# One-hot tables of a count build: a block takes the right table of its first tile from the block ahead of it

### What is the reference?

```python
# x: (1250, 1024); src, dst, edge_weight: (21250,), ordered by dst
W = zeros((1024, 1024)).at[dst, src].add(edge_weight)   # indices past 1023 are dropped
x = x + layernorm(x) @ W.T + L0_gnn_bias
x = x + moe_ffn(layernorm(x))                           # encoder, 8 experts, top 2, decoder, layernorm
deg = segment_sum(1, dst);  dinv = rsqrt(deg)
h = layernorm(x) @ L1_gnn_W
x = x + relu(segment_sum(h[src] * (dinv[src] * dinv[dst])[:, None], dst) + L1_gnn_b)
x = x + quantised_gated_ffn(layernorm(x))
```

### What does the change do?

From the second narrow block on, the first tile of a block is not given a right table again: TensorE reads the one that the block ahead holds in its last slot (slot 3 of the other parity), and only the left table is made. Six small operations behind the first block (`shared_tables`) work out for each block whether its first tile is the last one of the block ahead; if so `lo` moves on by one and a third table entry names the shared tile, otherwise that entry names the empty record behind the last tile, whose left table is all zeros. The front of a block has one fresh tile in place of two. Before VectorE overwrites the last slot it waits until TensorE is through the front of the block that reads it.

```diff
--- before.py
+++ after.py
@@ -28,6 +28,7 @@
 BLOCKS = 40
 WIDE = 2
 BANDS = D // WIN + WIDE
+NARROW = BANDS - WIDE
 CHUNKS = 10
 WCH = D // 128
 KD = D // 128
@@ -131,7 +132,8 @@
             zeros = sb(nc, scratch, "zeros", [P, 128], BF16)
             eye = sb(nc, scratch, "eye", [128, 96 + 128], BF16)
             iota_h = sb(nc, scratch, "iota_h", [128, BLOCKS * WIN], F16)
-            table = sb(nc, scratch, "table", [1, BANDS, 2], I32)
+            table = sb(nc, scratch, "table", [1, BANDS, 3], I32)
+            meeting = sb(nc, scratch, "meeting", [1, 4, NARROW - 1])
             left = [sb(nc, scratch, "left", [P, HOTS, 128], BF16),
                     nc.alloc_sbuf_tensor_at("left_odd", [P, ENDS, 128], BF16, offset=turned_at)]
             right = [sb(nc, scratch, "right", [P, HOTS, N], BF16),
@@ -247,13 +249,12 @@
         rstd_ready = sems(nc, ctx, *(f"rstd_ready{k}" for k in range(1, 5)))
         LAST = PAIRS - 1
         LOADS, LATER, EARLY = 14, 3, 4
-        NARROW = BANDS - WIDE
 
         def block_range(eng, registers, b):
 
-            eng.load(registers, table[0:1, bass.ds(b, 1), :])
-            return (eng.snap(registers[0], min_val=0, max_val=ET - ENDS - 1),
-                    eng.snap(registers[1], min_val=ENDS + 1, max_val=ET))
+            eng.load(registers, table[0:1, bass.ds(b, 1), 0:len(registers)])
+            limits = ((0, ET - ENDS), (ENDS + 1, ET), (0, ET))
+            return [eng.snap(r, min_val=low, max_val=high) for r, (low, high) in zip(registers, limits)]
 
         def pairs(eng, prologue, body):
 
@@ -442,7 +443,7 @@
         def _(dve):
             link = Steps(dve, dve_link, 0)
             dve.memset(zeros[:, :], 0.0).then_inc(coef_ready, 1)
-            dve.memset(record[:, ET, 0:2], -1.0)
+            dve.memset(record[:, ET, :], -1.0)
             dve.memset(coef[:, 0:ET, 3], 1.0).then_inc(coef_ready, 1)
 
 
@@ -492,25 +493,39 @@
             link(dve.tensor_tensor(rest[:, 1], rest[:, 0], coef[:, 0:ET, 0], ALU.subtract))
             dve.tensor_copy(coef[:, 0:ET, 1], rest[:, 1]).then_inc(coef_ready, 1)
             dve.wait_ge(bounds_turned, 2)
-            dve.tensor_copy(table[:, :, :].rearrange("a b k -> a k b"),
+            dve.tensor_copy(table[:, :, 0:2].rearrange("a b k -> a k b"),
                             TP[1][0:1, 0:2 * BANDS].rearrange("a (k b) -> a k b", k=2)).then_inc(table_ready, 1)
             dve.wait_ge(table_ready, 1)
             dve.wait_ge(coef_ready, 4)
             dve.wait_ge(cols_ready, 2)
 
-            bounds = [dve.alloc_register(n) for n in ("made_lo", "made_hi")]
+            bounds = [dve.alloc_register(n) for n in ("made_lo", "made_hi", "made_shared")]
             made = dve.alloc_register("middles_made")
             dve.reg_mov(made, 0)
 
-            def one_hots(b, odd, slot, t):
-
-
-                dve.scalar_tensor_tensor(
+            def shared_tables():
+
+                now, apart, same, index = (meeting[:, k, :] for k in range(4))
+                link(dve.tensor_copy(now, TP[1][0:1, 1:NARROW]))
+                link(dve.tensor_tensor(apart, TP[1][0:1, BANDS:BANDS + NARROW - 1], now, ALU.subtract))
+                link(dve.tensor_scalar(same, apart, 1.0, None, ALU.is_equal))
+                dve.tensor_tensor(table[:, 1:NARROW, 0], now, same, ALU.add)
+                link(dve.scalar_tensor_tensor(index, now, float(-ET), same, ALU.add, ALU.mult))
+                dve.tensor_scalar(table[:, 1:NARROW, 2], index, float(ET), None, ALU.add).then_inc(table_ready, 1)
+                dve.wait_ge(table_ready, 2)
+
+            def left_hots(b, odd, slot, t):
+
+
+                return dve.scalar_tensor_tensor(
                     left[odd][:, slot, :].rearrange("p a (k d) -> p (a k) d", k=4),
                     iota_h[0:P, bass.ds(WIN * b, WIN)].unsqueeze(1).broadcast_to([P, 4, WIN]),
                     record[:, bass.ds(t, 1), 0:1].rearrange("p a k -> p (a k)"),
                     coef[:, bass.ds(t, 1), :].rearrange("p a k -> p (a k)").unsqueeze(2).broadcast_to([P, 4, WIN]),
                     ALU.is_equal, ALU.mult)
+
+            def one_hots(b, odd, slot, t):
+                left_hots(b, odd, slot, t)
                 return right_hots(odd, slot, t)
 
             def right_hots(odd, slot, t):
@@ -519,23 +534,27 @@
                                          ALU.is_equal)
 
             def one_hots_of(b, odd):
-                lo, hi = block_range(dve, bounds, b)
+                first = isinstance(b, int) and b == 0
+                lo, hi, *shared = block_range(dve, bounds[0:2] if first else bounds, b)
                 dve.wait_ge(front_free, b + 1)
-                one_hots(b, odd, slice(0, 1), lo)
-                one_hots(b, odd, slice(1, 2), lo + 1).then_inc(front_ready, 1)
-                with dve.Fori(lo + 2, hi - 2) as t:
+                if not first:
+                    left_hots(b, odd, slice(0, 1), shared[0])
+                one_hots(b, odd, slice(1, 2), lo).then_inc(front_ready, 1)
+                with dve.Fori(lo + 1, hi - 2) as t:
                     n = dve.snap(made, min_val=0, max_val=BANDS * ET)
                     dve.wait_ge(middle_free, n + 1)
                     one_hots(b, 0, bass.ds(n % MIDDLE + ENDS, 1), t).then_inc(middle_ready, 1)
                     dve.reg_add(made, made, 1)
                 dve.wait_ge(back_free, b + 1)
                 one_hots(b, odd, slice(2, 3), hi - 2)
+
+                dve.wait_ge(front_free, b + 2)
                 one_hots(b, odd, slice(3, 4), hi - 1).then_inc(back_ready, 1)
 
             def ring_is_free():
 
                 n = dve.snap(made, min_val=0, max_val=BANDS * ET)
-                dve.wait_ge(front_free, NARROW + 1)
+                dve.wait_ge(front_free, NARROW + 2)
                 dve.wait_ge(back_free, NARROW + 1)
                 dve.wait_ge(middle_free, n + MIDDLE)
                 dve.nop(nofuse=True)
@@ -544,7 +563,7 @@
 
 
                 first = WIN * NARROW + 128 * (b - NARROW)
-                lo, hi = block_range(dve, bounds, b)
+                lo, hi = block_range(dve, bounds[0:2], b)
                 with dve.Fori(lo, hi, 2) as t:
                     n = dve.snap(made, min_val=NARROW, max_val=BANDS * ET)
                     dve.wait_ge(middle_free, n)
@@ -636,6 +655,8 @@
             first_step = Steps(dve, steps_first, 0)
             for b in range(5):
                 one_hots_of(b, b % 2)
+                if b == 0:
+                    shared_tables()
             with dve.Fori(0, WCH // 2 - 1) as g:
                 for par in range(2):
                     for k in range(4):
@@ -839,12 +860,13 @@
             used = pe.alloc_register("middles_used")
             pe.reg_mov(used, 0)
 
-            def products(out, odd, slot, start=False, stop=False):
+            def products(out, odd, slot, start=False, stop=False, shared=None):
                 lhs = left[odd][:, slot, :].rearrange("p a d -> p (a d)")
+                table_of, there = (odd, slot) if shared is None else shared
                 for at in range(0, N, 512):
                     size = min(512, N - at)
                     ins = pe.matmul(out[:, at:at + size], lhs,
-                                    right[odd][:, slot, at:at + size].rearrange("p a d -> p (a d)"),
+                                    right[table_of][:, there, at:at + size].rearrange("p a d -> p (a d)"),
                                     start=start, stop=stop)
                 return ins
 
@@ -854,11 +876,13 @@
 
                 pe.wait_ge(block_copied, b + 1)
                 pe.wait_ge(front_ready, b + 1)
-                products(out, bank, slice(0, 1), start=True)
-                products(out, bank, slice(1, 2)).then_inc(front_free, 1)
+                first = isinstance(b, int) and b == 0
+                if not first:
+                    products(out, bank, slice(0, 1), start=True, shared=(1 - bank, slice(3, 4)))
+                products(out, bank, slice(1, 2), start=first).then_inc(front_free, 1)
 
                 pe.matmul(out[:, bass.ds(WIN * b, WIN)], eye[0:WIN, 0:128], eye[0:WIN, 96:96 + WIN], start=False, stop=False)
-                with pe.Fori(lo + 2, hi - 2):
+                with pe.Fori(lo + 1, hi - 2):
                     n = pe.snap(used, min_val=0, max_val=BANDS * ET)
                     pe.wait_ge(middle_ready, n + 1)
                     products(out, 0, bass.ds(n % MIDDLE + ENDS, 1)).then_inc(middle_free, 1)
@@ -952,6 +976,8 @@
                 wait_at(pe, f_done[u % 2], 6 * p + u // 2 + 2)
 
             for k in range(4):
+                if k == 1:
+                    pe.wait_ge(table_ready, 2)
                 build(k, k % 2)
             with pe.Fori(0, WCH // 2 - 1) as g:
                 for par in range(2):
```

### What did one profiled run look like?

The page is one execution under the profiler, slowest core; times in us unless marked ns, Lnnn a source line. Parts: engine busy times, 40 slices in busy tenths (PEclk is TensorE's granted clock), DMA queues, the critical chain, the costliest instruction groups (busy, mean ns, idle before and its releaser), DMA issues. The chain is left out here.

```text
span 879.0 us, 13319 instructions
## 1 busy us (share of the span) xinstructions
PE 770.0 (88%) x4007; PEld 581.8 (66%) x4008; DVE 600.3 (68%) x1193; ACT 323.0 (37%) x502; POOL 180.8 (21%) x186
## 2 busy tenths in 40 slices
PE   3887787889899999999988999999999499987297
PEld 1444343457676767767665878877777399977275
DVE  8999999873457668494656442467998765638764
ACT  0999889431213212122166545320000232136510
POOL 0243434213323313230210110002444000310000
PEclk9999999999999999999967999999999799999599
DMA  1455554452300000000220014030000010000033
GB/s 39 87 85 103 114 104 73 63 147 86 116 1 0 0 0 0 0 1 0 66 82 0 1 32 183 1 144 1 0 0 0 1 56 18 0 1 1 0 116 118
DMA packets 24167, 40.40 MB, mean 46 GB/s; under 512 B 7532, under 2 KB 14281, under 8 KB 24127
## 3 DMA queue, kind: packets, MB, share of 16 engines
q1 hardware_dynamic: 19105, 26.17, 8.8%
q0 software_dynamic: 3072, 8.39, 7.3%
q10 hardware_dynamic: 1950, 5.33, 1.9%
HBM read 23.18 MB, written 8.33 MB: 36 GB/s over the span
## 5 line engine op out<-in xcount | busy, mean ns | idle before, releaser
L846 PE MATMUL B<-right,left 125*128 (+2 forms) x417 | 91.5, 358 | 19.8 <-DVE right L517 13.1
L393 POOL DMA_DIRECT2D totals<-block_out x64 | 56.6, 1031 | 115.5 <-DMA totals<-block_out 63.5
L846 PEld LDWEIGHTS B<-right,left 125*128 (+1 forms) x417 | 37.7, 100 | 57.1 <-issue 27.7
L517 DVE TENSOR_SCALAR right<-iota_h,record 125x1250 f16 (+1 forms) x139 | 75.3, 542 | 0.0
L2087 PE MATMUL H<-qT_high,guT_high 128*128 128x250 f32 (+1 forms) x240 | 69.5, 289 | 1.6 <-DVE qT_low L1757 1.6
L2087 PE MATMUL H<-qT_low,guT_high 128*128 128x250 f32 (+1 forms) x240 | 68.0, 283 | 0.0
L2087 PE MATMUL H<-qT_high,guT_low 128*128 128x250 f32 (+1 forms) x240 | 67.9, 283 | 0.0
L610 DVE TENSOR_TENSOR X<-Y,X 125x512 f32 (+1 forms) x20 | 13.8, 691 | 77.0 <-PE Y L939 75.9
L939 PE MATMUL Y<-WT_high,xT_high 128*125 128x512 f32 x160 | 65.9, 412 | 0.0
L939 PE MATMUL Y<-WT_low,xT_high 128*125 128x512 f32 x160 | 63.0, 394 | 0.0
L939 PE MATMUL Y<-WT_high,xT_low 128*125 128x512 f32 x160 | 62.9, 393 | 0.0
(11 more groups left out here) (285 smaller groups left out, 1870.7 us busy)
## 6 DMA issues: line engine op xcount, KB each, us to landing
totals<-block_out POOLq DMA_DIRECT2D x64, 128.0 KB, 4.1
out<-X SPq DMA_DIRECT2D x20, 250.0 KB
w1raw<-in_L_gnn_W SPq DMA_DIRECT2D x4, 1024.0 KB, 8.9
ct_dram<-ct_stage ACTq DMA_DIRECT2D x10, 312.5 KB
X<-in_x SPq DMA_DIRECT2D x6, 500.0 KB
X<-in_x ACTq DMA_DIRECT2D x4, 500.0 KB
CT<-ct_dram SPq DMA_DIRECT2D x2, 937.5 KB
GU<-in_L_ffn_w_gate SPq DMA_DIRECT2D x1, 1536.0 KB, 6.4
```

The costliest lines, as they stand in the source:

```text
L393: pool.dma_start(totals[lanes, par], block_out[32 * part - 32:32 * part, q], accum_op=ALU.add).then_inc(added_up[par][q], 16)
L517: return dve.tensor_scalar(right[odd][:, slot, :].rearrange("p a d -> p (a d)"), iota_h[0:P, 0:N], record[:, bass.ds(t, 1), 1:2].rearrange ...
L846: ins = pe.matmul(out[:, at:at + size], lhs, right[odd][:, slot, at:at + size].rearrange("p a d -> p (a d)"), start=start, stop=stop)
```

### How long did it take before?

| | |
|---|---|
| time, median of 3 runs | 881.49 us (872.87 to 882.04) |
| profiled execution | 880.81 us, span 879.0 us |
| mean granted TensorE clock | 0.953 |
| busy in the span | PE 770.0 us, DVE 600.3, ACT 323.0, POOL 180.8 |
| right tables (L517) | 75.3 us in the group of the page, 542 ns each |
| left tables (L508) | 36.7 us in the group of the page, 343 ns each |
| copies of a block (L1114, counts) | 38.6 us, 1207 ns each |

### Did it help?

New time over old: 1.0101, so slower.

The changed kernel takes 888.76 us (median of 4 runs, 885.88 to 893.18) against 881.55 us before: ratio 1.0101, 95% interval 1.0066 to 1.0136. It is 7.2 us slower, where 879.0 was forecast and 870 to 883 was the range. The profiled execution took 886.92 us, span 885.0 us.

The account below looks back on a forecast made before the run. It took ScalarE's three copies a block to pace most narrow blocks, VectorE just ahead. Three tables (1.4 us), other table waits (at most 1.1) and perhaps a shorter pause were together taken as 2.5: 881.5 - 2.5 = 879.0 us, range 870 to 883.

Parts of the forecast that it names:

- the list of what the change adds: Narrow count build: six one-lane operations after the first block, about 1 to 1.5 us, and one wait normally long past.
- freed of 31 tables: VectorE, narrow blocks after the first: 31 right tables fewer at 0.46 us, about 14.3 us, most becoming idle time.
- ScalarE's copies set the pace: Narrow blocks: ScalarE's three copies a block pace most blocks; 17.7 us of TensorE's waits end with block_out, 4.7 with right tables.
- The gain: 2.5 us together, chiefly the last three narrow blocks, where three tables give 1.4 us; other table waits and ScalarE's wait shrink.
- The bound on what the other waits for tables could give: TensorE's waits for right tables outside the last three narrow blocks: at most 4.7 - 3.6 = 1.1 us.
- The rival named beforehand: New wait and lost VectorE lead start 31 blocks 0.1 us later; with 1.5 us added operations, about 886 us; no own chance.

### Why was the prediction wrong?

The main cause: the change made VectorE load three registers a block in place of two, and the load holds its sequencer for that time. The shortest such load went from 0.53 to 0.74 us, the median of the narrow blocks from 0.73 to 1.25 us and the longest from 1.90 to 4.15 us. With the third register taken out of the changed kernel it took 880.1 us in place of 888.8; with a third, unused register put into the kernel before, that took 888.1 in place of 881.7. The register is worth 8.6 us one way and 6.4 us the other, where the loss was 7.2. In the profiled execution the last narrow block came 9.7 us later, and 4.8 us of the delay of the changed kernel came back in a later stage, where TensorE's granted clock was 0.91 in place of 0.60; why it was is open.

- The step that failed is the list of what the change adds: six small operations and one wait, while everything else stays. It left out the third number that each block reads into a register, and so put its cost at nothing. The diff shows it, `bounds` with three names and a table of three columns; but the page of the profile counts no register instruction as busy, and the prediction added up only what it counts. The loads of the narrow blocks took 18.1 us more in all. It isn't the 0.21 us more of the shortest loads, 6.5 us over 31 blocks, that makes the loss, though the sizes are near: of the 9.7 us by which the last narrow block came later, 9.5 arose in three blocks, behind loads of 3.32, 4.15 and 2.51 us. With two registers no load of VectorE took longer than 1.96 us.
- VectorE was to be freed of 31 tables, 14.3 us, most of it to become idle time. In the main this was so: its busy time fell by 10.4 us, with 1.1 us of added operations in that; and in the changed kernel with two registers VectorE's idle time up to the last copy was 22.4 us, against 13.7 in the kernel before. What was not seen is that fewer queued tables also hide less of a load. With three registers in the kernel before, the longest load took 3.59 us and VectorE stood idle behind it for 2.70, so that 0.90 us were hidden; in the changed kernel it was 3.71 us behind 4.15, with 0.44 us hidden. The third register delayed the last narrow block by 7.2 us in the first and by 12.8 us in the second, in one profiled execution each.
- That ScalarE's copies set the pace was right for the kernel before, and holds as soon as the load is short: with four registers from entries of 16 bytes TensorE's waits ended 20.0 us with the copy and 2.9 + 1.7 us with tables. In the changed kernel it was 2.4 us with the copy and 28.3 us with tables.
- The gain was put at 2.5 us, mostly in the last three narrow blocks. Without the third register the changed kernel ended the narrow blocks 3.1 us before the kernel before, but only 0.7 of it came from the last three, and 1.4 were there at the first copy. At the end of the program 1.5 us were left, with an interval that just reaches no change, so the size is neither confirmed nor refuted. The kernel with the load of four registers took 2.1 us less than the kernel before, but its load is also shorter than the one of the kernel before. The bound on what the other waits for tables could give, 1.1 us, left out 1.6 us that ended with tables of the odd buffer.
- The rival named beforehand was that the new wait and the lost lead cost 0.1 us a block, which came to 886 us. It had the right direction and the wrong mechanism. With both waits in place and two registers the time was 880.1 us, and nearly all of VectorE's idle time in the changed kernel stood ahead of a block's first left table; behind it, after the first block, it was a single 0.19 us and gaps of 0.07 us or less.

The Trainium skill, on the page "Runtime: NRT & Kernel Launch", section "Instruction fetch mechanics", puts the load of registers that the runtime adds, from HBM, at about 200 ns a register, in bulk too. For the step from two to three registers, here from SBUF, the trace has 0.21 us, near that figure. For four registers from entries of 16 bytes it does not agree: 0.34 us for all four is less than the 0.52 us of two, and the measurement decides.

Left open: why the longest loads reach 4 us. The four longest of the changed kernel ran while the accumulating transfers and those of ScalarE's queue, which stores the counts and loads parts of x, were both under way. But so did the kernel before's two longest, of 1.81 and 1.90 us, and TensorE's loads of two registers, which the change leaves alone, reached 2.81 us before and 2.93 us after. No run took that traffic away.

### What carries over to other kernels?

Count a loop's register loads, waits and register operations as work of the sequencer, with their times from the trace, the longest ones too, beside the engine's own. Here a long load was mostly hidden for only 0.4 to 1.1 us, by the tables that were still queued, and taking work off the engine shortened that. An idle stretch put down to "issue" just ahead of the first instruction of an iteration is the sign. It costs only where another engine then waits: with two registers VectorE idled longer than in the kernel before, and the time did not rise. Where an iteration reads small numbers from a table, loading four at once from entries of 16 bytes was shorter here than loading two or three (0.34 us against 0.52 and 0.74), and the kernel took 879.6 us where it took 888.8 with three; so where a third number is added, try a fourth.

### What did the runs show of the hardware?

- VectorE's load of registers from SBUF took 0.52 us at its shortest for two registers, 0.74 us for three, and 0.34 us for four from entries that begin a multiple of 16 bytes from the start of the table; from any other entry four took 0.96 us or more. The steps of about 0.2 us look like one trip for each number, and the 0.34 us like one for all four; that is a reading of the times, not shown by itself. The Trainium skill, "Advanced Engine Details and Errata", section "SBUF Cachelines", gives SBUF 16-byte cachelines. The runs of four registers with entries of 16 and of 20 bytes fit that, but three registers from entries of 16 bytes still took 0.74 us, so the line alone doesn't make a load short.
- While a load is out, the sequencer gives its engine nothing: behind one of 4.15 us VectorE stood idle for 3.71 us, and the only wait between passed in 0.10 us.
- The same load of three registers took from 0.74 to 4.15 us within one execution, and with entries of four numbers from 0.74 to 4.70.
